# A four-layer graph kernel on eight cores: x3 of six pairs turned by blocks through DRAM, low part out of SBUF

## The chip, the cores and the metric

The kernel runs on the eight cores of one Trainium2 chip, each with 16 of the 128 graphs and all the weights. The metric is device microseconds of the slowest core, from its first instruction to its last with what lies around them. Nothing passes between the cores.

## What is computed

Four graph layers, each followed by an addition and a layer norm over 256 features, for 128 graphs of 128 nodes:

```python
x = _layernorm(x + _L0_gnn_ref(x, adj, L0_gnn_W))                  # relu([x, adj @ x / degree] @ W.T)
x = _layernorm(x + _L1_gnn_ref(x, adj, nodemask, Wqk, Wv))         # softmax over nodes of q . (adj @ k), times v
x = _layernorm(x + _L2_gnn_ref(x, adj, W1, b1, gamma, beta, W2, b2))  # two hypergraph convolutions, relu and norm between
x = _layernorm(x + _L3_gnn_ref(x, adj, Wv, bv, aw, ab, Wk, bk))    # three hops over an attention matrix, below

# the last layer, in short
e = leaky_relu(sj[:, None, :] + si[:, :, None] + ab[0], negative_slope=0.2)
T = A * exp(e);  T = T / (sum(T, axis=-1, keepdims=True) + 1e-12)
H = x3 @ Wk[0] + bk[0] + (T @ x3) @ Wk[1] + bk[1] + (T @ (T @ x3)) @ Wk[2] + bk[2]
```

x3 is the input of the last layer, the result of the third norm.

## The kernel before

A core works on its 16 graphs as 8 pairs. Every step of a pair is a task, such as `project:3` (the task `project` of pair 3), and each engine runs its tasks in an order written out by hand in a text: `PE_ORDER`, `DVE_ORDER`, `ACT_ORDER`, `POOL_ORDER` and `SP_ORDER` (the DMA queue of SyncE). The pairs are interleaved, a few stages apart. In `PE_ORDER` the number behind the `@` is the PSUM bank of the product. Buffers in SBUF are units of a few sizes, and the texts `UNIT_SPLIT`, `UNIT_MIDDLE` and so on say in which place each pair's buffer lies; `free` makes a task wait for the readers of the buffer that held the place before. An engine that waits for a semaphore holds everything that stands behind it in its own order. TensorE, VectorE (DVE), ScalarE (ACT), GpSimd (POOL) and SyncE (SP) run side by side.

Products in full precision are made of three fp32r products: each operand is split into a high part, rounded by ScalarE, and a low part, the difference, by VectorE or GpSimd. `three` (lines 719 to 723) issues high by high, high by low, low by high. So the groups of lines 721, 722 and 723 hold nearly all the matmuls.

What bears on the change:

- The third norm of a pair is `sum_x3` (VectorE), `stats_x3` and `moments_x3` (VectorE), `root_x3` (GpSimd), `make_x3` (ScalarE, line 1049). It leaves x3 with nodes on the partitions. The products of the last layer need it turned, with features on the partitions. `flip_x3` turns it on TensorE: four transposes of 128x128 into one bank (`turn_features`, line 741; `flip_x1` shares that line). `round_x3T` (ScalarE, line 1039) rounds the bank to the high part, and `split_x3T` (VectorE, line 1237) subtracts for the low part.
- `hop_two_a` and `hop_two_b` read the split x3T, then `bias_scores`, `spread_scores`, `sum_edges` (ScalarE, line 1140: the score of the row added as a bias, Identity), `leak_edges` (VectorE, line 1384: max of the edge and 0.2 of it), `exp_edges` (ScalarE, line 1146), `weigh_edges` (VectorE, line 1391, with the adjacency in `adj_c`), `invert_rows`, `norm_rows`, `flip_edges`, `hop_one`, `hop_zero`, `sum_out`, the last norm and `store`.
- `load_rows` issues four copies under one semaphore: `vectors` (15 KB), and `b1`, `b2` and `ab`, each broadcast from DRAM to all partitions. `make_scores` (TensorE, line 771), `mask_w`, `weigh_w2` and `bias_x2` wait for all four.
- TensorE starts with `neighbors:0`, `self:0`, `mixer:0`; the first loads are `wb`, `xT:0`, `wa`, `adjT:0`.
- At the end pair 7 is finished graph by graph: `zero_a`, `zero_b`, `sum_a`, `sum_b`, `make_a`, `make_b`.

Of the kernel before, what the change touches and what calls it, by code (L numbers as in the profile page):

```python
# [12 lines left out]
P = 128  # L13
# [10 lines left out]
    neighbors:0@0 self:0@1 mixer:0@2 aggregate:0@3 mixer:1@4 neighbors:1@5 mixer:2@6 self:1@7 aggregate:1@0 neighbors:2@2  # L24
    mixer:3@4 self:2@3 aggregate:2@1 self:3@5 mixer:4@6 make_g:0@2 neighbors:3@4 make_scores:0@0 self:4@7 neighbors:4@1
    flip_x1:0@3 self:5@0 neighbors:5@4 keys:0@6 flip_x1:1@2 aggregate:3@1 aggregate:4@3 weigh:0@4 mixer:5@6 mixer:6@1
    mixer:7@3 neighbors:6@5 neighbors:7@4 keys:1@7 flip_x1:2@6 aggregate:5@2 values:0@1 values:1@3 keys:2@5 flip_x1:3@4
    flip_x1:4@2 weigh:1@0 weigh:2@6 aggregate:6@7 keys:3@5 keys:4@0 flip_x1:5@4 weigh:3@2 spread:1@6 weigh:4@5 self:6@7
    keys:5@0 gather_w:1@2 values:2@6 weigh:5@4 values:3@5 values:4@7 make_mean:0@0 spread:3@2 values:5@1 mix:0@3 self:7@4
    mix:1@0 hidden_a:0@3 hidden_b:0@2 gather_w:3@0 aggregate:7@3 flip_x1:6@0 hidden_b:1@2 flip_h_b:0@6 flip_h_a:0@5  # L30
    hidden_a:1@3 keys:6@0 values:6@4 mix:2@3 weigh:6@2 flip_h_b:1@5 spread:5@0 project:0@6 flip_x1:7@2 hidden_a:2@3 mix:3@5
    gather_w:5@0 keys:7@6 hidden_b:2@2 weigh:7@3 hidden_b:3@0 convolve:0@7 flip_h_b:2@5 flip_h_a:1@6 flip_h_a:2@1
    hidden_a:3@2 mix:4@3 spread:7@7 mix:5@5 values:7@2 hidden_b:4@0 gather_w:7@7 hidden_a:4@3 hidden_b:5@5 flip_x3:0@7
    project:1@6 flip_h_a:3@1 flip_h_a:4@3 hop_two_b:0@0 flip_h_b:3@4 flip_h_b:4@2 hop_two_a:0@7 mix:6@6 hidden_a:5@1
    spread_scores:0@3 mix:7@4 project:2@2 flip_h_b:5@1 flip_h_a:5@3 hidden_b:6@5 hidden_b:7@6 hidden_a:6@0 hidden_a:7@7
    flip_edges:0@4 convolve:1@2 convolve:2@1 flip_h_b:6@3 flip_h_a:6@0 project:3@5 project:4@7 flip_x3:1@6 flip_h_b:7@2
    flip_h_a:7@1 project:5@3 project:6@0 flip_x3:2@5 hop_two_b:1@7 convolve:3@2 hop_two_a:1@6 hop_two_a:2@1
    spread_scores:1@3 convolve:4@0 hop_one:0@5 hop_two_b:2@2 convolve:5@4 convolve:6@3 spread_scores:2@6 flip_edges:1@7
    project:7@0 flip_x3:3@5 flip_x3:4@4 hop_one:1@1 flip_x3:5@2 hop_two_a:3@3 hop_two_a:4@6 hop_two_b:3@7 hop_two_b:4@0
    hop_two_a:5@5 spread_scores:3@4 spread_scores:4@1 convolve:7@2 hop_two_b:5@3 flip_edges:2@7 flip_x3:6@4 hop_zero:0@0  # L40
    spread_scores:5@6 hop_zero:1@1 hop_two_b:6@2 hop_two_a:6@7 flip_x3:7@4 flip_edges:3@0 flip_edges:4@6 hop_one:2@3
    spread_scores:6@5 flip_edges:5@1 hop_two_a:7@4 hop_one:3@0 hop_two_b:7@2 hop_zero:2@7 spread_scores:7@5 flip_edges:6@3
    hop_zero:3@6 hop_one:4@1 hop_one:5@0 flip_edges:7@2 hop_zero:4@4 hop_one:6@7 hop_one:7@5 hop_zero:5@3 zero_a:7@6
    hop_zero:6@1 zero_b:7@0"""

DVE_ORDER = """
    split_wb:0 split_first_a:0 split_first_b:0 count_edges:0 split_wa:0 invert_count:0 count_edges:1 split_xwb:0
    sum_degree:0 invert_count:1 make_dn:0 count_edges:2 invert_count:2 make_dn:1 invert_degree:0 add_x1:0 split_xwb:1
    count_edges:3 invert_count:3 make_dn:2 sum_degree:1 split_xwb:2 count_edges:4 sum_degree:2 invert_count:4 make_dn:3
    count_edges:5 invert_count:5 stats_x1:0 invert_degree:1 moments_x1:0 invert_degree:2 add_x1:1 add_x1:2 count_edges:6  # L50
    invert_count:6 sum_degree:3 copy_scores:0 split_xwb:3 stats_x1:1 invert_degree:3 moments_x1:1 make_dn:4 count_edges:7
    sum_degree:4 split_g:0 split_xwb:4 split_x1T:0 invert_count:7 invert_degree:4 split_xwb:5 sum_degree:5 stats_x1:2
    moments_x1:2 invert_degree:5 add_x1:3 reduce_w:0 add_x1:4 make_dn:5 split_x1T:1 make_dn:6 make_dn:7 split_xwb:6
    stats_x1:3 split_xwb:7 moments_x1:3 stats_x1:4 moments_x1:4 add_x1:5 split_x1T:2 sum_degree:6 sum_degree:7 stats_x1:5
    moments_x1:5 invert_degree:6 reduce_w:1 split_x1T:3 split_x1T:4 reduce_w:2 mask_w:1 reduce_w:3 max_w:1 split_x1T:5
    reduce_w:4 invert_w:1 add_x1:6 sum_x2:0 sum_x2:1 stats_x2:0 stats_x2:1 reduce_w:5 moments_x2:0 moments_x2:1 mask_w:3
    mask_w:5 max_w:3 center_w2:0 invert_degree:7 stats_x1:6 split_zT:0 moments_x1:6 invert_w:3 split_zT:1 scale_a:0
    scale_b:0 sum_x2:2 sum_x2:3 stats_x2:2 stats_x2:3 split_x1T:6 moments_x2:2 moments_x2:3 add_x1:7 scale_a:1 scale_b:1
    split_h_a:0 split_h_b:0 stats_x1:7 stats_h:0 moments_x1:7 moments_h:0 reduce_w:6 split_zT:2 max_w:5 split_bias:0
    split_h_b:1 stats_h:1 scale_projected:0 moments_h:1 invert_w:5 split_x1T:7 scale_a:2 sum_x2:4 split_zT:3 stats_x2:4  # L60
    sum_x2:5 scale_b:2 stats_x2:5 moments_x2:4 moments_x2:5 reduce_w:7 stats_h:2 sum_x3:0 split_h_b:2 stats_x3:0 mask_w:7
    scale_a:3 scale_b:3 max_w:7 moments_h:2 moments_x3:0 split_zT:4 invert_w:7 split_zT:5 stats_h:3 split_h_a:1 split_h_a:2
    moments_h:3 scale_a:4 scale_b:4 sum_x2:6 sum_x2:7 stats_x2:6 stats_x2:7 moments_x2:6 moments_x2:7 split_x3T:0
    scale_projected:1 split_h_a:3 split_h_a:4 stats_h:4 split_h_b:3 moments_h:4 bias_scores:0 split_h_b:4 scale_a:5
    scale_b:5 leak_edges:0 split_zT:6 split_xw2:0 split_zT:7 stats_h:5 scale_projected:2 moments_h:5 split_h_b:5 split_h_a:5
    weigh_edges:0 invert_rows:0 scale_a:6 scale_b:6 scale_a:7 scale_b:7 sum_x3:1 sum_x3:2 stats_x3:1 split_h_b:6
    moments_x3:1 split_h_a:6 stats_x3:2 scale_projected:3 moments_x3:2 stats_h:6 stats_h:7 moments_h:6 moments_h:7
    scale_projected:4 split_h_b:7 split_x3T:1 split_h_a:7 scale_projected:5 scale_projected:6 split_x3T:2 sum_x3:3
    bias_scores:1 stats_x3:3 split_edgesT:0 split_xw2:1 sum_x3:4 leak_edges:1 stats_x3:4 weigh_edges:1 moments_x3:3
    invert_rows:1 moments_x3:4 split_hop:0 bias_scores:2 sum_x3:5 split_xw2:2 sum_x3:6 stats_x3:5 leak_edges:2 moments_x3:5  # L70
    stats_x3:6 split_edgesT:1 moments_x3:6 scale_projected:7 split_x3T:3 split_x3T:4 weigh_edges:2 invert_rows:2 split_hop:1
    split_x3T:5 bias_scores:3 bias_scores:4 split_xw2:3 split_xw2:4 sum_x3:7 leak_edges:3 leak_edges:4 split_edgesT:2
    stats_x3:7 weigh_edges:3 moments_x3:7 invert_rows:3 bias_scores:5 split_x3T:6 sum_out:0 split_xw2:5 leak_edges:5
    stats_out:0 weigh_edges:4 weigh_edges:5 invert_rows:4 invert_rows:5 sum_out:1 moments_out:0 stats_out:1 bias_scores:6
    moments_out:1 split_x3T:7 split_edgesT:3 split_xw2:6 leak_edges:6 split_hop:2 weigh_edges:6 split_edgesT:4
    split_edgesT:5 split_hop:3 invert_rows:6 bias_scores:7 split_xw2:7 sum_out:2 stats_out:2 split_edgesT:6 moments_out:2
    leak_edges:7 sum_out:3 weigh_edges:7 stats_out:3 invert_rows:7 moments_out:3 split_hop:4 split_hop:5 split_edgesT:7
    sum_out:4 stats_out:4 moments_out:4 split_hop:6 split_hop:7 sum_out:5 stats_out:5 sum_a:7 moments_out:5 sum_out:6
    stats_out:6 make_a:7 moments_out:6 sum_b:7 make_b:7"""

ACT_ORDER = """
    round_wb:0 round_first_a:0 round_first_b:0 round_wa:0 round_adjT:0 round_adjT:1 round_xwb:0 scale_inc:0 round_wv:0
    scale_inc:1 round_xT:1 copy_mixer:0 round_xT:2 round_adjT:2 copy_mixer:1 round_mixer:0 round_mixer:1 scale_inc:2
    scale_agg:0 round_xwb:1 round_xT:3 round_adjT:3 relu_x1:0 copy_mixer:2 scale_inc:3 round_mixer:2 round_two:0 round_xwb:2
    copy_mixer:3 scale_inc:4 round_adjT:4 scale_inc:5 scale_agg:1 round_xT:4 scale_agg:2 make_x1:0 relu_x1:1 relu_x1:2
# [159 lines left out]
def ranks():  # L245

    found = {}
    for name, tasks in TOGETHER.items():
        for order in (PE_ORDER, DVE_ORDER, ACT_ORDER, POOL_ORDER):
            mine = [word.split("@")[0] for word in order.split() if word.split(":")[0] in tasks]  # L250
            found.update({(word.split(":")[0], int(word.split(":")[1])): n + 1 for n, word in enumerate(mine)})
    return found


RANK = ranks()
SHARED = {task: name for name, tasks in TOGETHER.items() for task in tasks}

# [1248 lines left out]
```

## Time and profile before

| what | before |
|---|---|
| time, median of 3 runs | 216.16 us (213.69 to 217.08) |
| the profiled execution: its time | 216.44 us |
| the profiled execution: span of its slowest core (core 6) | 214.7 us |
| spans of the eight cores | 209.5 to 214.7 us |
| TensorE busy on core 6 | 200.2 us, 93% of the span |
| VectorE, ScalarE, GpSimd busy | 157.3, 144.4, 123.2 us |
| DMA | 14.62 MB, 10,261 packets |

The time is that of the whole execution; the span is from the first to the last instruction of a core, and everything read from the trace lies in it. A matmul's busy time covers its way through the array, and one begins before the last has ended; their pace is the distance of their starts.

### The profile page before, as it was taken

What the parts mean: (1) busy time and instruction counts of PE and PEld (TensorE: products, weight loads), DVE (VectorE), ACT (ScalarE), POOL (GpSimd) and SP (SyncE); (2) the same over time, 40 slices, a digit from 0 to 9 for tenths busy, and PEclk for the clock granted to TensorE, in tenths of its full rate; (3) what the DMA queues carried; (4) which work ended last, traced back from release to release, by engine and by line L of the source; (5) the groups of instructions that cost most, each with busy time, mean ns of one, the idle gap of its engine ahead of it and who ended that gap; (6) DMA issues with size and microseconds to landing.
All of it is one profiled execution on the core that took longest, in us unless ns stands there. A gap on an engine that the chain in (4) does not pass through costs nothing.

```text
span 214.7 us, 4754 instructions; the slowest of 8 cores (209.5 to 214.7 us)
## 1 busy us (share of the span) xinstructions
PE 200.2 (93%) x1536; PEld 192.8 (90%) x1536; DVE 157.3 (73%) x526; ACT 144.4 (67%) x330; POOL 123.2 (57%) x233
## 2 busy tenths in 40 slices
PE   4789949999999999999999999999999999999980
PEld 4679949999999998999889997999999999999970
DVE  1546618478566668999999999995997897775372
ACT  3597835899974287994784983672588779663412
POOL 3299919898999894875581574376244224030233
PEclk9999985999999999999999999999999999999997
DMA  4999889547520000000000000000000003101103
GB/s 116 261 308 256 71 179 280 181 127 186 127 52 3 2 0 5 0 0 0 3 2 0 3 2 5 24 0 0 5 24 19 8 24 102 52 29 71 49 3 147
DMA packets 10261, 14.62 MB, mean 68 GB/s; under 512 B 1398, under 2 KB 5884, under 8 KB 10236
## 3 DMA queue, kind: packets, MB, share of 16 engines
q1 hardware_dynamic: 10236, 14.31, 24.7%
q8 instruction: 13, 0.21, 0.4%
q14 instruction: 12, 0.10, 0.2%
HBM read 12.21 MB, written 2.10 MB: 67 GB/s over the span
## 4 chain that ended last, share of the span: by engine, by line
PE 82%; DMA 9%; SPq 3%; POOL 1%; DVE 1%; issue 1%; ACT 0%; POOLq 0%
PE bank L721 22%; PE bank L722 21%; PE bank L723 21%; DMA ab_all<-in_ab 6%; PE bank L897 3%; PE bank L837 3%; PE bank L878 3%; PE bank L741 3%; DMA units_middle<-in_w 3%; SPq L557 1%; PE bank L948 1%; PE bank L941 1%; PE bank L966 1%; POOL units_split_half L627 1%; PE bank L771 1%; PE bank L868 1%
## 5 line engine op out<-in xcount | busy, mean ns | idle before, releaser
L721 PE MATMUL bank<-w_hi,units_split 128*128 128x256 f32 (+1 forms) x160 | 52.3, 327 | 2.4 <-DVE w_lo L1196 1.5
L722 PE MATMUL bank<-w_lo,units_split 128*128 128x256 f32 (+1 forms) x160 | 49.9, 312 | 0.0
L723 PE MATMUL bank<-w_hi,units_split 128*128 128x256 f32 (+1 forms) x160 | 49.8, 311 | 0.0
L1237 DVE TENSOR_TENSOR units_split<-bank,units_split 128x512 fp32r<-128x512 f32 x40 | 27.2, 686 | 13.4 <-ACT units_split L1039 12.6
L721 PEld LDWEIGHTS bank<-w_hi,units_split 128*128 128x128 f32 x160 | 31.4, 196 | 4.0 <-DVE w_lo L1196 1.7
L723 PEld LDWEIGHTS bank<-w_hi,units_split 128*128 128x128 f32 x160 | 31.3, 196 | 1.4
L722 PEld LDWEIGHTS bank<-w_lo,units_split 128*128 128x128 f32 x160 | 31.5, 197 | 1.0
L1049 ACT ACTIVATE units_middle<-units_middle,offset,rstd 128x256 f32<-128x256 f32 x48 | 25.9, 600 | 9.3 <-POOL offset L660 9.1
L655 POOL TENSOR_TENSOR mean_minus<-moments,minus_one 128x2 f32<-128x2 f32 x31 | 6.2, 199 | 42.4 <-DVE moments L1260 42.4
L1039 ACT ACTIVATE units_split<-bank 128x512 fp32r<-128x512 f32 x40 | 23.5, 599 | 9.5 <-PE bank L723 6.1
L657 POOL TENSOR_TENSOR rstd<-variance_eps,minus_half 128x2 f32<-128x2 f32 x39 | 27.2, 697 | 3.1
L721 PE MATMUL bank<-units_split,units_split_half 128*128 128x256 f32 x64 | 18.7, 292 | 0.0
L721 PE MATMUL bank<-wk_hi,units_split 128*128 128x256 f32 x64 | 18.3, 286 | 0.0
L1252 DVE BATCH_NORM_STATS2 stats<-units_middle 128x6 f32<-128x256 f32 x48 | 17.5, 412 | 1.0 <-POOL units_middle L681 1.0
L723 PE MATMUL bank<-wk_hi,units_split 128*128 128x256 f32 x64 | 18.1, 283 | 0.0
L722 PE MATMUL bank<-units_split,units_split_half 128*128 128x256 f32 x64 | 18.0, 282 | 0.0
L722 PE MATMUL bank<-wk_lo,units_split 128*128 128x256 f32 x64 | 18.0, 281 | 0.0
L723 PE MATMUL bank<-units_split,units_split_half 128*128 128x256 f32 x64 | 18.0, 280 | 0.0
L633 POOL TENSOR_TENSOR units_split<-units_middle,units_split 128x512 fp32r<-128x512 f32 x8 | 10.3, 1288 | 7.9 <-ACT units_split L1058 7.9
L1049 ACT ACTIVATE y_out<-y_out,offset,rstd 128x256 f32<-128x256 f32 x14 | 7.6, 596 | 9.5 <-POOL offset L660 9.5
L1346 DVE SCALAR_TENSOR_TENSOR units_wide<-bank,dn_col,b_all 128x512 f32<-128x512 f32 x16 | 11.3, 746 | 1.6 <-PE bank L723 1.4
L721 PEld LDWEIGHTS bank<-units_split,units_split_half 128*128 128x128 f32 x64 | 12.2, 191 | 0.1
(166 smaller groups left out, 615.7 us busy)
## 6 DMA issues: line engine op xcount, KB each, us to landing
xT_in<-in_nodes_t SPq DMA_DIRECT2D x8, 256.0 KB, 8.9
x_in<-in_nodes SPq DMA_DIRECT2D x8, 256.0 KB, 5.1
out<-y_out SPq DMA_DIRECT2D x7, 256.0 KB, 2.0
adjT_in<-in_nodes_t SPq DMA_DIRECT2D x8, 128.0 KB, 8.1
adj_in<-in_nodes_t SPq DMA_DIRECT2D x8, 128.0 KB, 6.6
masks_in<-in_nodes SPq DMA_DIRECT2D x8, 128.0 KB, 4.8
units_wide<-in_w SPq DMA_DIRECT2D x2, 512.0 KB, 5.2
adj_c<-in_nodes_t SPq DMA_DIRECT2D x8, 128.0 KB, 2.6
```

What stands on the lines that cost most here:

```text
L633: pool.tensor_tensor(flat(of(lo, t)), flat(of(full, t)), flat(of(hi, t)).bitcast(F32), ALU.subtract).then_inc(S[task], 1)
L657: last = pool.tensor_tensor(rstd[:, norm, t.pair], variance_eps[:, norm, t.pair], minus_half[:], ALU.pow)
L721: pe.matmul(dst, rows[0], columns[0], start=start, stop=False)
L722: pe.matmul(dst, rows[0], columns[1], start=False, stop=False)
L723: return pe.matmul(dst, rows[1], columns[0], start=False, stop=stop)
L741: last = pe.transpose(bank[:, at:at + P], src[:, b, c * P:(c + 1) * P], ident[:, :])
L837: last = pe.matmul(bank[:, b * N:(b + 1) * N], of(keysT, t)[:, c, b], of(x1T, t)[:, c, b], start=c == 0, stop=c == FC - 1)
L1039: act.activation(as_row(of(dst, t)), bank_of(source, t)[:, 0:width], ACT.Copy)\
L1049: last = act.activation(x, x, ACT.Identity, bias=offset[:, norm, t.pair, b:b + 1], scale=rstd[:, norm, t.pair, b:b + 1])
L1237: dve.tensor_tensor(as_row(of(lo, t)), bank_of(source, t)[:, 0:width], as_row(of(hi, t)).bitcast(F32), ALU.subtract)\
L1252: last = dve.bn_stats(stats[:, norm, t.pair, b], of(NORMED[norm], t)[:, b])
L1346: dve.scalar_tensor_tensor(of(hidden, t)[:, b], bank_of(product, t)[:, :], dn_col[:, t.pair, b:b + 1], b1_all[:], ALU.mult, ALU.add).then_ ...
```

## The change

Four things are changed, and the orders written anew around them.

1. x3 of pairs 1 to 6 isn't turned by TensorE. `block_x3` (VectorE) transposes it in blocks of 32x32 inside SBUF; eight sends (`send_x3`, SP), one for each of 4 groups of 32 partitions and each graph, write it to a scratch tensor in DRAM in runs of 32 floats, so that the blocks stand in turned order there; `fetch_x3` (SP) waits for them and reads the turned x3 back as one copy of 128x512. `round_x3T` then reads SBUF, and `lower_x3T` (VectorE) subtracts out of SBUF in place of `split_x3T`. Pairs 0 and 7 keep `flip_x3`, `round_x3T` out of the bank and `split_x3T`. Functions of the same form for x1 are there, with no pair named for them.
2. `leak_edges` is gone: `sum_edges` applies Prelu with a slope of 0.2 in place of Identity, and `exp_edges` waits for `sum_edges`.
3. `load_rows` becomes `load_vectors`, `load_ab`, `load_b2` and `load_b1`, each with a semaphore of its own. Their readers wait for the one that they read: `make_scores`, `mask_w`, `weigh_w2` for `vectors`; `copy_scores` for `ab`; `bias_x2` for `b2`; `scale_a` and `scale_b` for `b1`. `load_vectors` stands behind `load_adjT:5`, `load_ab` behind `load_x:1`, `load_b2` and `load_b1` behind `load_adj_c:1`, after the last `load_x`.
4. All orders and places are new. TensorE starts with `mixer:0`, `self:0`, `neighbors:0`, `neighbors:1`; the first loads are `adjT:0`, `wa`, `xT:0`, `wb`. ScalarE starts with `round_adjT:0`, `scale_inc:0`, `round_wa:0`, `copy_mixer:0`, `round_mixer:0`. The number that a wait counts to is now taken from the order of the task's engine, since pairs of one task may come out of turn.

```diff
+BY_BLOCKS = dict(x1=(), x3=(1, 2, 3, 4, 5, 6))
...
+        blocks = dict(x1=unit("x1_blocks", [PAIR, FC, 4, 32]), x3=unit("x3_blocks", [PAIR, FC, 4, 32]))
+        turned = dict(x1=unit("x1T_turned", [FC, PAIR, N]), x3=unit("x3T_turned", [FC, PAIR, N]))
...
+        scratch = {name: nc.dram_tensor(f"{name}_turned", [max(1, len(pairs)), 4, 32, FC, PAIR, 4, 32], F32, kind="Internal").ap()
+                   for name, pairs in BY_BLOCKS.items()}
...
+            def send(name):
+                def go(t):
+                    sp.wait_ge(S["block_" + name], count("block_" + name, t.pair))
+                    there = scratch[name][BY_BLOCKS[name].index(t.pair)]
+                    for a in range(4):
+                        for b in range(PAIR):
+                            sp.dma_start(there[:, :, :, b, a].rearrange("k j c i -> j c k i"), of(blocks[name], t)[32 * a:32 * a + 32, b])\
+                                .then_inc(sent[name][BY_BLOCKS[name].index(t.pair) % 2], 16)
+                return go
+
+            def fetch(name):
+                def go(t):
+                    n = BY_BLOCKS[name].index(t.pair)
+                    free(sp, name + "T_turned", t)
+                    wait_sent(sp, name, t.pair)
+                    sp.dma_start(flat3(of(turned[name], t)), scratch[name][n].rearrange("k j c b a i -> (k j) (c b a i)"))\
+                        .then_inc(fetched[name][n % 2], 16)
+                return go
...
-                load_rows=load("load_rows", None, (vectors[:], vectors_in), (b1_all[:], b1.partition_broadcast(P)),
-                               (b2_all[:], b2.partition_broadcast(P)), (ab_all[:], ab.partition_broadcast(P))),
+                load_vectors=load("load_vectors", None, (vectors[:], vectors_in)),
+                load_b1=load("load_b1", None, (b1_all[:], b1.partition_broadcast(P))),
+                load_b2=load("load_b2", None, (b2_all[:], b2.partition_broadcast(P))),
+                load_ab=load("load_ab", None, (ab_all[:], ab.partition_broadcast(P))),
...
+            def turned_source(name, t):
+
+                if t.pair in BY_BLOCKS[name]:
+                    wait_fetched(act, name, t.pair)
+                    return flat3(of(turned[name], t))
+                act.wait_ge(S["flip_" + name], count("flip_" + name, t.pair))
+                return bank_of("flip_" + name, t)[:, :]
...
-                    last = act.activation(of(edge, t)[:, b], bank_of("spread_scores", t)[:, b * P:(b + 1) * P], ACT.Identity,
-                                          bias=scores[:, t.pair, b, 1:2])
+                    last = act.activation(of(edge, t)[:, b], bank_of("spread_scores", t)[:, b * P:(b + 1) * P], ACT.Prelu,
+                                          bias=scores[:, t.pair, b, 1:2], alpha=SLOPE)
...
+            def block(name):
+                def go(t):
+                    dve.wait_ge(S["make_" + name], t.done())
+                    free(dve, name + "_blocks", t)
+                    dve.transpose(as_row(of(blocks[name], t)), flat(of(NORMED[{"x1": N_X1, "x3": N_X3}[name]], t)))\
+                        .then_inc(S["block_" + name], 1)
+                return go
+
+            def lower_turned(name, hi, lo):
+                def go(t):
+                    dve.wait_ge(S[f"round_{name}T"], count(f"round_{name}T", t.pair))
+                    dve.tensor_tensor(flat3(of(lo, t)), flat3(of(turned[name], t)), flat3(of(hi, t)).bitcast(F32), ALU.subtract)\
+                        .then_inc(S[f"lower_{name}T"], 1)
+                return go
```

The part of SP's order from the last loads on, and the part of VectorE's order from `block_x3:4` to `lower_x3T:4`, after the change:

```
load_x:7 load_adj_c:0 load_adj_c:1 load_b2:0 load_b1:0 send_x3:1 fetch_x3:1 load_adj_c:2 send_x3:2 send_x3:3 fetch_x3:2
fetch_x3:3 load_adj_c:3 send_x3:4 fetch_x3:4 load_adj_c:4 send_x3:5 fetch_x3:5 store:0 send_x3:6 fetch_x3:6 load_adj_c:5
load_adj_c:6 store:1 load_adj_c:7 store:2 store:3 store:4 store_a:7 store:5 store:6 store_b:7

block_x3:4 invert_rows:1 scale_projected:6 lower_x3T:3 bias_scores:2 stats_out:0 moments_x3:5 moments_out:0 split_xw2:1
split_xw2:2 scale_projected:7 split_edgesT:1 sum_x3:6 weigh_edges:2 stats_x3:6 block_x3:5 lower_x3T:4
```

## Rows read from the trace of the kernel before

**Rows 1.** Busy us by stretch, core 6: PE, PEld, DVE, ACT, POOL, PEclk, DMA, GB/s

```profile
40.00:200.00 160.00, 159.97 (x1256) 153.56 (x1255) 130.90 (x419) 114.32 (x256) 92.79 (x171) 1.00 0.11 30
100.00:160.00 60.00, 59.97 (x444) 56.00 (x443) 55.81 (x156) 38.53 (x81) 30.89 (x61) 1.00 0.02 6
```

**Rows 2.** TensorE in order of time, core 6: start, us, instruction, idle before

```profile
30.39 1.42 PE L771 MATMUL bank<-vectors,units_wide 128*128 128x2 f32 x8 [3.02 <-DMA ab_all<-in_ab]
...
32.52 0.56 PE L721 MATMUL bank<-w_hi,units_split 128*128 128x256 f32 x1
...
37.58 0.33 PE L723 MATMUL bank<-w_hi,units_split 128*128 128x256 f32 x1
...
38.55 0.28 PE L721 MATMUL bank<-w_hi,units_split 128*128 128x256 f32 x1
...
39.98 0.28 PE L721 MATMUL bank<-w_hi,units_split 128*128 128x256 f32 x1
```

**Rows 3.** One us of TensorE on core 6: busy, granted clock, DMA share, GB/s

```profile
31.00:32.00 1.00, 1.00 (x6) 0.50 0.98 352
```

**Rows 4.** TensorE in order of time, core 5

```profile
26.91 0.95 PE L771 MATMUL bank<-vectors,units_wide 128*128 128x2 f32 x8
...
28.17 0.36 PE L721 MATMUL bank<-w_hi,units_split 128*128 128x256 f32 x1
...
33.63 0.48 PE L721 MATMUL bank<-w_hi,units_split 128*128 128x256 f32 x1 [1.90 <-POOL units_split L623]
```

**Rows 5.** Spans of three cores and their mean granted clock

```profile
core 5: 211.8 us, clock 0.983
core 6: 214.7 us, clock 0.977
core 7: 210.7 us, clock 0.995
```

**Rows 6.** The chain that ended last, in order of time: start, us, what

```profile
177.88 0.44 PE bank L741 x4
...
207.25 0.70 DVE y_out L1421
```

**Rows 7.** Stretches of core 6: clock, DMA share, GB/s

```profile
134.00:135.00 1.00, 1.00 0.39 129
180.00:186.00 6.00, 1.00 0.24 90
24.00:26.00 2.00, 1.00 0.85 54
```

**Rows 8.** Instructions on two tiles: ns min/median/max, first and last start

```profile
L687 POOL TENSOR_TENSOR units_middle<-units_middle,b_all x8: 1276/1284/1295, 76.8 to 124.7; 128x512 f32<-128x512 f32 x8
...
L532 SPq DMA_DIRECT2D x_in<-in_nodes x8: 327/384/686, 11.9 to 56.9; - x8
```

**Rows 9.** DMA queue, issues by line with us to landing, one issue in time

```profile
q1 hardware_dynamic: 10236, 14.31, 24.7%
...
out<-y_out SPq DMA_DIRECT2D x7, 256.0 KB, 2.0
...
adj_c<-in_nodes_t SPq DMA_DIRECT2D x8, 128.0 KB, 2.6
...
133.02 0.33 SPq L540 DMA_DIRECT2D adj_c<-in_nodes_t  x1
```

**Rows 10.** Groups by line, shapes apart: busy us, mean ns, idle before

```profile
L1237 DVE TENSOR_TENSOR units_split<-bank,units_split 128x512 fp32r<-128x512 f32 x40 | 27.2, 686 | 13.4 <-ACT units_split L1039 12.6 <-ACT units_middle L1073 0.4
...
L1039 ACT ACTIVATE units_split<-bank 128x512 fp32r<-128x512 f32 x40 | 23.5, 599 | 9.5 <-PE bank L723 6.1 <-PE bank L741 2.8 <-PE bank L878 0.2
...
L1140 ACT ACTIVATE units_narrow<-bank,scores 128x128 f32<-128x128 f32 x16 | 4.9, 370 | 0.8 <-PE bank L941 0.8
...
L1384 DVE SCALAR_TENSOR_TENSOR units_narrow<-units_narrow 128x256 f32<-128x256 f32 x8 | 4.2, 530 | 1.0 <-ACT units_narrow L1140 1.0
...
L998 ACT ACT_TABLE_LOAD x1 | 1.3, 1283 | 0.7 <-PEq L1499 0.7
```

## What the change does to the time

> **What bounds the kernel now.** I read the spans of the cores, the busy time by stretch, the matmuls in order of time around the one long stall, the chain of waits, then the groups by line and the DMAs. From 40 to 200 us TensorE is busy 159.97 of 160 us [rows 1], while VectorE in the 60 us from 100 to 160 us is busy 55.8 and ScalarE 38.5. So in the middle every matmul taken away is time won, and VectorE has only 4.2 us of slack in those 60 us: it is the next bound. Ahead of 40 us TensorE is late: `make_scores` waits 3.02 us for `ab_all` [rows 2], the last of the four copies behind `load_rows`; after that the granted clock is 0.50 of full, the 1.2 GHz level [rows 3], and 24 matmuls from 32.52 us on run at half rate: the 23 steps to 37.58 us take 5.06 us, 0.220 each, while the 12 steps from 38.55 to 39.98 us take 0.119 each [rows 2]. On core 5 `make_scores` waits for nothing, but a later wait of 1.90 us is followed by slow matmuls too [rows 4]. The slowest cores (core 6: 214.7 us, clock 0.977) are those with this loss; core 7 shows 0.995 and 210.7 us [rows 5]. After TensorE's last product VectorE starts `sum_out:6` at 207.25 us [rows 6], and 7.4 us of sums, norm and store follow to the end.
>
> The profiled execution took 216.44 us, 1.74 us more than its slowest span of 214.7; the median of the runs is 216.16. I sum against 216.44 and treat the two as one.
>
> **Turns on TensorE that go.** Six `flip_x3` of four transposes each go. Four transposes take 0.44 us in the chain [rows 6], in which TensorE is the whole time the last to finish, so 6 x 0.44 = 2.6 us go. Pairs 0 and 7 keep theirs.
>
> **The stall at `make_scores`.** It now waits for `load_vectors` alone, which stands in SP's queue ahead of `load_ab`, with `b1` and `b2` moved behind `load_adj_c:1`. The broadcasts were expensive: from 24 to 26 us the DMA engines are 85% busy and move 54 GB/s [rows 7]. On core 6 the wait of 3.0 goes. With it goes the slow clock: 24 matmuls at 0.220 against 0.119 is 24 x 0.10 = 2.4 us, and `make_scores` itself took 32.52 - 30.39 = 2.13 us there and 28.17 - 26.91 = 1.26 on core 5 [rows 2, 4], 0.87 more: together 3.3. Lower bound of this gain: nothing, if another early wait takes its place. What the new waits cost: `bias_x2:0` on GpSimd and `scale_a` on VectorE now wait for `b2` and `b1`; these are issued after the last `load_x`, at 56.9 us in the trace, and the first reader runs at 76.8 us [rows 8], so some 20 us hide a load whose like took 2.6 us from issue to landing [rows 9]. Were that cover gone, GpSimd's roots behind `bias_x2:0` would wait.
>
> **The start.** The first product is now `mixer:0`, and `adjT:0` is loaded first. `mixer:0` no longer waits for weights, but `self:0` comes after `copy_mixer`, `round_mixer` and both halves of `round_first` on ScalarE. I take 0, with 2 us to either side: an early wait for an input's split, such as core 5's of 1.90 us [rows 4], could go or come once more.
>
> **Leaking by Prelu.** Eight VectorE instructions of 0.53 us (`leak_edges`, line 1384) go, 4.2 us, and a hand-over between two engines in each pair's chain of edges. The activation takes Prelu for Identity; with the same operands I take the same 0.37 us [rows 10].
>
> **The new work on VectorE.** Six block transposes of 128x512 come. None is in the trace; the nearest row is a subtraction of the same size, 0.69 us [rows 10], which I take: 4.1 us; from 0.37 (the smallest activation of a quarter of the size) to the 1.29 us of GpSimd's sum of that size [rows 8] it would be 2.2 to 7.7 us. The subtraction out of SBUF in place of PSUM costs the same 0.69. So VectorE gains 4.2 and pays 4.1: nothing on balance.
>
> **The way through DRAM.** In place of a turn of 0.44 us and a read of PSUM, x3 of a pair goes: `block_x3` (VectorE), eight sends, a wait on SP, a fetch, `round_x3T` (ScalarE), `lower_x3T` (VectorE). The last send is issued 7 x 0.33 = 2.3 us after the first [rows 9], lands 2.0 us later like a store, the fetch takes 2.6 us like a load of `adj_c` [rows 9], rounding 0.60 [rows 10]: 7.5 us. What hides it: in VectorE's order 26 to 28 instructions lie between `block_x3` and `lower_x3T` for pairs 4, 5 and 6, at 55.8/156 = 0.36 us each [rows 1] some 10 us. For pairs 2 and 3, sent one after the other, 33 lie between, 12 us. Pair 1 has 16, all large ones, which I count like the others. ScalarE waits at `round_x3T`, but has 21 idle us of 60 there [rows 1].
>
> The unknown is the sends. Each pair sends 256 KB in pieces of 32 floats: 2,048 packets of 128 bytes, 128 on each of 16 engines. A load of `adj_c` (128 packets of 1 KB) keeps the engines busy 39% of one us: 0.39 x 16 / 128 = 49 ns a packet. Two stores (256 packets of 2 KB) take 24% of 6 us: 90 ns [rows 7]. A line through both gives 8 ns and 41 ns per KB, so 13 ns for 128 bytes; the upper end is the mean of all packets, 24.7% x 16 x 214.7 / 10,236 = 83 ns [rows 9]. Up to 2.6/128 = 21 ns the issues set the pace. With p ns in us the path is 4.9 + 128p; what VectorE waits is 4(128p - 5.1) + (256p - 7.1) = 768p - 27.5 us in all, less the 4.2 us of slack. So up to 41 ns it costs nothing; I take the line's side, 13 to 41, and no wait that reaches TensorE. Behind SP's new waits (`fetch_x3:k` for its sends, `send_x3:k` for the blocks) stand `load_adj_c:2` to `:7`, whose reader is `weigh_edges`, and the first stores; `send_x3:6` also stands behind `store:0`. Each wait is as long as the path above, and hop products are what waits for it.
>
> By the Trainium skill, "DMA: Bandwidth & Descriptors", section Specifications, a transfer keeps line rate only from pieces of 512 bytes up, and smaller ones are read, modified and written. The two rows above are both over that size, so no row here shows it; it speaks for rival B.
>
> **The sum.** Core 6: 214.7 - 2.6 - 3.0 - 3.3 = 205.8. Core 5 loses its turns and the slow rate: 211.8 - 2.6 - 1.6 (16 matmuls, 0.10 each) = 207.6. Core 7 has nothing but the turns to lose: 210.7 - 2.6 = 208.1 and is now last. With 1.74 outside, 209.8; I forecast 210 us.
>
> **Rivals.**
> A. The DRAM path costs a little: p at 42 to 54 ns, or the queue of SP late by 1 to 2 us for each pair. For it: VectorE's little slack. Against it: TensorE ran 160 us without a gap, so its operands are ready well ahead. 768 x 0.049 - 27.5 - 4.2 = 5.9 us at the 1 KB packet's price: 216.
> B. Slower than before: the packets of 128 bytes cost 60 ns or more, VectorE and ScalarE, in order, stand at `lower_x3T` and `round_x3T` six times, and TensorE runs dry. At 60 ns 768 x 0.06 - 27.5 - 4.2 = 14.4 us: 224; at 83 ns, 242. It decides from 55 ns. For it: the mean packet of 83 ns. Against: that mean holds the crowded start.
> C. Prelu and Exp don't share a table. The one table load took 1.28 us [rows 10]; the new order of ScalarE changes between the two 14 times, 18 us of its 21 idle, and two loads lie in each pair's chain of edges: I put 4 us on it, 214. Against: Copy, Identity, Relu and Exp get by with one load here. By the Trainium skill, "ScalarE activation tables: per-element evaluation and per-set limits", section What a function is on this engine, two functions in different sets are one load apart and two in one set need none; which holds for this pair no row shows.
> D. The start: the reordered loads leave a wait of 2 us on some core and the clock falls again, as on core 5 (16 slow matmuls, 1.6, to core 6's 3.3). 2 + 2 to 3: 214.
>
> **How the numbers follow.** Forecast 0.55 (207 to 213 by itself), A 0.15, B 0.13, C 0.05, D 0.12. A measurement can tell some 2% here, 4.3 us: faster is below 211.8, slower above 220.5. The forecast's case is below 211.8 nine times in ten, 0.50; A and D give 0.05 more: faster 0.55. B is slower, 0.13; the rest 0.32 within. The range runs from 206, the forecast with the start's 2 us gained and the last core a little better, to 220, all of A, C and D, and leaves out B.
>
> **What would show it.** Right: no wait of TensorE on `ab_all`, a clock of 0.99 or more on all cores, 24 fewer transposes of `units_middle`, `lower_x3T` with waits below 1 us in VectorE's groups, sends landing in 2 to 4 us, one table load. Wrong: TensorE idle between 130 and 190 us released by `lower_x3T`'s line, VectorE idle ahead of it by several us a pair, sends that land in 8 us or more (B), more than one table load (C), half a clock before 45 us (D).

## The result, and the profile after

The changed kernel takes 224.86 us (224.24 to 226.28, 4 runs) against 215.22 us before (213.69 to 217.08, 4 runs): a ratio of 1.0447, 95% interval 1.0394 to 1.0501. I had forecast 210. Some executions, of the kernel before and of the others alike, fall into a slower state with a lower clock on a die; all times, ratios and means here leave those out. The runs were taken in groups, each beside the kernel before, whose median lay between 215.2 and 215.8 us. Every core is slower; that answers to [rows 5]:

```profile
core 4: 223.1 us, clock 0.967
...
core 7: 217.2 us, clock 0.979
```

The busy time by stretch of core 4, which answers to [rows 1] (columns as there), says where: TensorE, without a gap before, is busy 70.53 of the 80 us from 120 to 200. Single microseconds of the same view stand below: TensorE stands idle from 134, 158 and 171 us on for 2.4 to 2.8 us each, and after each the granted clock is 0.50, the 1.2 GHz level; two of the three are shown.

```profile
120.00:140.00 20.00, 17.47 (x114) 16.05 (x113) 16.82 (x46) 9.17 (x19) 6.86 (x13) 0.92 0.15 28
140.00:160.00 20.00, 18.11 (x147) 17.64 (x146) 14.04 (x36) 10.05 (x20) 7.30 (x16) 1.00 0.34 60
160.00:180.00 20.00, 16.66 (x114) 16.52 (x115) 14.89 (x54) 12.81 (x35) 7.57 (x18) 0.83 0.32 64
180.00:200.00 20.00, 18.29 (x153) 17.94 (x152) 13.46 (x53) 14.44 (x40) 2.55 (x8) 1.00 0.30 89
134.00:135.00 1.00, 0.07 (x1) 0.00 (x0) 0.00 (x0) 0.04 (x1) 0.00 (x0) 1.00 0.33 127
137.00:138.00 1.00, 1.00 (x6) 1.00 (x6) 1.00 (x4) 0.87 (x4) 0.00 (x0) 0.50 0.02 8
160.00:161.00 1.00, 0.09 (x1) 0.12 (x1) 0.69 (x1) 0.97 (x5) 0.00 (x0) 0.78 0.00 0
161.00:162.00 1.00, 1.00 (x5) 1.00 (x6) 0.51 (x4) 1.00 (x4) 0.00 (x0) 0.50 0.00 0
```

Added up over such single microseconds from 120 to 206 us, core 4 loses 9.45 us idle (1 less the busy time) and 4.82 us to the clock (busy time times 1 less the granted clock); on core 4 before, the same sums were 0.05 and 0. The other cores lose 8.5 to 12.3 us in the same two ways. The waits (engine, tile and line <- releaser: us in total, times, longest) name the chain: ScalarE at `round_x3T` (L1122) waits for the fetch, VectorE at `lower_x3T` (L1363) for ScalarE, TensorE for VectorE. L997, `spread_scores`, hangs on the same chain: `bias_scores` stands behind `lower_x3T:1` in VectorE's order.

```profile
PE bank L772 <- DVE units_split L1363: 6.4, 3, 2.8
PE bank L772 <- DVE units_split L1497: 3.1, 1, 3.1
...
PE bank L997 <- DVE scores L1460: 2.5, 1, 2.5
...
ACT units_split L1122 <- DMA units_middle<-x_turned: 15.3, 4, 5.4
...
DVE units_split L1363 <- ACT units_split L1122: 12.4, 4, 3.7
```

Two ways in order of time: pair 2, whose sends and fetch share SP with those of pair 3, up to TensorE's start at 160.91 us, and pair 4, from the block transpose at 162.02 us on:

```profile
142.22 0.70 DVE L1356 STREAM_TRANSPOSE units_middle<-units_middle 128x512 f32<-128x512 f32 x1
...
142.95 11.88 SPq L577 DMA_DIRECT2D x_turned<-units_middle  x16
154.93 2.48 SPq L586 DMA_DIRECT2D units_middle<-x_turned  x2
...
159.41 0.63 ACT L1122 ACTIVATE units_split<-units_middle 128x512 fp32r<-128x512 f32 x1 [5.36 <-DMA units_middle<-x_turned]
...
160.07 0.69 DVE L1363 TENSOR_TENSOR units_split<-units_middle,units_split 128x512 fp32r<-128x512 f32 x1 [3.67 <-ACT units_split L1122]
...
160.91 0.55 PE L772 MATMUL bank<-w_two_hi,units_split 128*128 128x258 f32 x1 [2.80 <-DVE units_split L1363]
...
162.02 0.71 DVE L1356 STREAM_TRANSPOSE units_middle<-units_middle 128x512 f32<-128x512 f32 x1 [0.36 <-ACT units_middle L1105]
...
162.76 5.16 SPq L577 DMA_DIRECT2D x_turned<-units_middle  x8
169.34 0.33 SPq L586 DMA_DIRECT2D units_middle<-x_turned  x1
...
172.47 0.63 ACT L1122 ACTIVATE units_split<-units_middle 128x512 fp32r<-128x512 f32 x1 [2.54 <-DMA units_middle<-x_turned]
...
173.13 0.69 DVE L1363 TENSOR_TENSOR units_split<-units_middle,units_split 128x512 fp32r<-128x512 f32 x1 [2.46 <-ACT units_split L1122]
...
173.97 0.36 PE L772 MATMUL bank<-w_two_hi,units_split 128*128 128x258 f32 x1 [2.43 <-DVE units_split L1363]
```

For pair 4, from the end of the block transpose at 162.73 to `lower_x3T` at 173.13 pass 10.4 us, where I had 7.5. Eight sends keep SP 5.16 us; the fetch can go at 169.34, 6.6 us after the first send (I had 4.3), and rounding starts 3.1 us later (I had 2.6). VectorE came to `lower_x3T` 2.46 us before that, 7.9 us after the block, where I had counted on 10. Late by 2.9 on one side, covered 2.1 us less on the other: a wait of 2.5 us. For pair 2 the way is longer still: 17.2 us from the end of its block transpose at 142.92 to `lower_x3T` at 160.07, with sixteen sends on SP ahead of the fetch. VectorE covers 13.5 of them.

The price of one issue stands in the instructions on the tile (count: ns min/median/max, first and last start):

```profile
L577 SPq DMA_DIRECT2D x_turned<-units_middle x48: 569/611/1477, 124.5 to 183.8; - x48
L586 SPq DMA_DIRECT2D units_middle<-x_turned x6: 325/329/546, 132.2 to 185.9; - x6
...
DMA to landing us min/median/max: 1.9/2.0/4.5
```

A send takes SP 0.61 us in the median; the 0.33 that I had from `adj_c` [rows 9] is right for the fetch. The groups by line answer to [rows 10]: the transpose 0.71, the subtraction 0.69, the Prelu activation 0.37, one table load.

```profile
L1356 DVE STREAM_TRANSPOSE units_middle<-units_middle 128x512 f32<-128x512 f32 x6 | 4.2, 706 | 0.5 <-ACT units_middle L1105 0.5
L1363 DVE TENSOR_TENSOR units_split<-units_middle,units_split 128x512 fp32r<-128x512 f32 x6 | 4.1, 690 | 12.4 <-ACT units_split L1122 12.4
...
L1211 ACT ACTIVATE units_narrow<-bank,scores 128x128 f32<-128x128 f32 x16 | 5.0, 372 | 0.1
...
L1088 ACT ACT_TABLE_LOAD x1 | 1.3, 1283 | 0.7 <-PEq L1583 0.7
```

### The profile page after: what moved, and what is told of

It reads as the page before. It is cut to its first block, busy times and chain, and to the rows that moved or that the text cites. A ratio compares the mean times of both kernels' runs of the same rounds, so it can differ in the third digit from the quotient of the medians.

```text
span 223.1 us, 4772 instructions; the slowest of 8 cores (217.2 to 223.1 us)
## 1 busy us (share of the span) xinstructions
PE 201.2 (90%) x1512; PEld 193.6 (87%) x1512; DVE 157.2 (70%) x524; ACT 145.6 (65%) x330; POOL 123.5 (55%) x233
## 4 chain that ended last, share of the span: by engine, by line
PE 54%; DVE 13%; DMA 12%; SPq 11%; issue 4%; ACT 3%; POOL 1%; POOLq 0%; DVEq 0%; ACTq 0%
PE bank L772 14%; PE bank L773 14%; PE bank L774 13%; SPq L577 11%; DMA units_middle<-x_turned 6%; DVE stats L1324 3%; PE bank L893 3%; DMA xT_in<-in_nodes_t 3%; DMA x_turned<-units_middle 3%; PE bank L934 2%; PE bank L792 1%; PE bank L924 1%; DVE units_split L1309 1%; DVE units_middle L1356 1%; ACT units_split L1122 1%
## 5 line engine op out<-in xcount | busy, mean ns | idle before, releaser
L772 PEld LDWEIGHTS bank<-w_hi,units_split 128*128 128x128 f32 x160 | 31.8, 199 | 4.5 <-issue 3.3
L774 PEld LDWEIGHTS bank<-w_hi,units_split 128*128 128x128 f32 x160 | 31.6, 197 | 1.5
L1309 DVE TENSOR_TENSOR units_split<-bank,units_split 128x512 fp32r<-128x512 f32 x34 | 22.9, 682 | 13.8 <-ACT units_split L1095 10.1
L1095 ACT ACTIVATE units_split<-bank 128x512 fp32r<-128x512 f32 x24 | 13.9, 600 | 9.8 <-PE bank L774 8.4
L772 PE MATMUL bank<-w_two_hi,units_split 128*128 128x258 f32 x32 | 10.9, 342 | 6.9 <-DVE units_split L1363 6.4
L772 PEld LDWEIGHTS bank<-w_two_hi,units_split 128*128 128x128 f32 x32 | 7.3, 227 | 7.7 <-issue 7.6
L1122 ACT ACTIVATE units_split<-units_middle 128x512 fp32r<-128x512 f32 x6 | 3.8, 630 | 15.3 <-DMA units_middle<-x_turned 15.3
```

The source lines that it names most:

```text
L772: pe.matmul(dst, rows[0], columns[0], start=start, stop=False)
L774: return pe.matmul(dst, rows[1], columns[0], start=False, stop=stop)
L1095: act.activation(as_row(of(dst, t)), bank_of(source, t)[:, 0:width], ACT.Copy)\
L1309: dve.tensor_tensor(as_row(of(lo, t)), bank_of(source, t)[:, 0:width], as_row(of(hi, t)).bitcast(F32), ALU.subtract)\
```

## The experiments

**e1: all x3 turned on TensorE again**, the rest of the change as it is.

```
-BY_BLOCKS = dict(x1=(), x3=(1, 2, 3, 4, 5, 6))
+BY_BLOCKS = dict(x1=(), x3=())
 PE_ORDER:  flip_x3:1@7 behind hop_two_a:0, flip_x3:2@4 behind hop_zero:0, flip_x3:3@5 behind project:6,
            flip_x3:4@7 behind convolve:6, flip_x3:5@5 behind hop_zero:1, flip_x3:6@1 behind flip_edges:3
 DVE_ORDER: lower_x3T:k is split_x3T:k, no block_x3;  SP_ORDER: no send_x3, no fetch_x3
```

> All eight x3 are turned on TensorE again, the rest of the change stays. Theory (the way through DRAM is late, VectorE and ScalarE stand at lower_x3T and round_x3T, and TensorE, which had come to 127 us 3 us ahead of the kernel before, loses about 15 us after that): 224.9 - 15 + 2.6 for six turns = 209 to 213 us, no wait of TensorE for lower_x3T's successor over 1.5 us, granted clock at 0.95 or more in each stretch from 120 to 200 us. Rival 1 (the new order of the engines itself costs the time, wherever x3 is turned): 219 us or more. Rival 2 (half of it is the waits, the other half the order): 215 to 218.

Measured 214.02 us, ratio to the kernel before 0.9908 (0.9874 to 0.9941). By stretch, on its slowest core, TensorE has no gap:

```profile
140.00:160.00 20.00, 20.00 (x165) 19.54 (x164) 16.71 (x52) 12.91 (x28) 8.04 (x16) 1.00 0.02 8
160.00:180.00 20.00, 20.00 (x173) 20.00 (x172) 15.73 (x58) 15.82 (x42) 6.97 (x19) 1.00 0.11 35
```

So the way through DRAM costs the kernel 10.8 us (224.86 less 214.02), though it takes 2.6 us off TensorE; the new orders with x3 turned on TensorE cost nothing. They gain little either: the mean span over all cores and executions is 211.5 us in e1 and in the kernel before beside it. Only the slowest core of an execution comes earlier, at 212.2 us against 214.0 in the mean, since the cores lie closer together.

**e4: the trips run beside e1**: blocks, 48 sends and six fetches, and nobody computes from them.

```
+TRIPS = dict(x1=(), x3=(1, 2, 3, 4, 5, 6))     # who is sent and fetched; BY_BLOCKS stays empty
+            elif user and user[0] == "x3T_turned":
+                wait_fetched(eng, "x3", user[1])
```

> e1 with the block transposes on VectorE, all 48 sends and the six fetches of the changed kernel running beside it; nothing is computed from what they fetch, no engine waits for it but where a buffer is used again. Theory (the loss is the waiting for the way, not the load that it puts on VectorE, SP or the DMA engines): within 2 us of e1. Rival (contention: the 128-byte packets hold up adj_c and out, or VectorE's 4.1 us are on the path): 5 us or more over e1.

Measured 215.05 us (0.9942, 0.9921 to 0.9963): 1.0 us over e1. The whole load of the trips, with VectorE's 4.1 us and every 128-byte packet, costs about one microsecond. By subtraction the other 9.8 are waiting.

**e5 and e6: the same 48 sends in longer pieces**, 1 KB and 512 bytes. These two leave out the turn: what comes back is the blocks in another order, and the exponent of the edges is scaled by 0.01 to keep it finite.

```
-sp.dma_start(there[:, :, :, b, a].rearrange("k j c i -> j c k i"), of(blocks[name], t)[32 * a:32 * a + 32, b])
+sp.dma_start(flat_there[32 * (2 * a + b):32 * (2 * a + b) + 32],       # e5; e6: 64 rows of half the length
+             of(blocks[name], t)[32 * a:32 * a + 32, b].rearrange("j b c k i -> j (b c k i)"))
```

> The changed kernel with the same 48 sends of 32 KB, each written to DRAM as 32 pieces of 1 KB in place of 256 of 128 bytes (x3T is then not x3 turned but its blocks in another order, and the exponent of the edges is taken at 1/100 to keep it finite). Theory (SP needs 0.61 us for a send because of its 256 pieces, where its other loads need 0.33): SP's median for a send falls to 0.33 to 0.40 us, eight take under 3.2 us, the way is 2 to 2.5 us shorter, and of the 10 us that the waits cost some 4 to 8 come back: 217 to 221 us. Rival 1 (the price is one of each DMA, whatever its pieces): a send stays at 0.57 to 0.61 us, and the time at 223 to 226. Rival 2 (the small packets on the DMA engines are what is slow): a send stays at 0.6 us, but from a send's issue to its landing falls well under 2.0 us, with 218 to 222.

> As e5 with 64 pieces of 512 bytes in a send (the same is left out). Theory (price by pieces): a send between that of e5 and 0.61 us and near e5's, 0.35 to 0.45 us, the time within 2 us of e5. Rival 1 (price by DMA): 0.57 to 0.61 us and 223 to 226.

Measured 212.03 (0.9834, 0.9799 to 0.9869) and 212.38 us (0.9837, 0.9808 to 0.9866). On e5:

```profile
L577 SPq DMA_DIRECT2D x_turned<-units_middle x48: 302/422/1014, 125.3 to 172.1; - x48
...
DMA to landing us min/median/max: 1.5/1.6/2.9
```

e6 shows 303/421/1990 ns and the same 1.6 us. A send is 0.19 us cheaper to issue and lands 0.4 us sooner, and 12.5 to 12.8 us come back, more than the 4 to 8 that I expected: all of the 10.8 that the way cost, and 1.6 to 2.0 us of the turns besides. But 32 and 64 pieces cost the same, which a price by pieces doesn't explain.

**e7: both graphs of a pair in one send**, four sends of 512 pieces; all of x3 is turned.

```
-for b in range(PAIR): sp.dma_start(there[:, :, :, b, a] ..., of(blocks[name], t)[32 * a:32 * a + 32, b])
+sp.dma_start(there[:, :, :, :, a].rearrange("k j b c i -> j (b c) k i"),
+             of(blocks[name], t)[32 * a:32 * a + 32].rearrange("j b c k i -> j (b c) k i"))
-sp.dma_start(flat3(of(turned[name], t)), scratch ...)
+for b in range(PAIR): sp.dma_start(of(turned[name], t)[:, :, b], scratch[name][n][:, :, b] ...)
```

> The changed kernel with both graphs of a pair in one send: 24 sends of 64 KB and 512 pieces of 128 bytes, and each pair's fetch in two. The same bytes and pieces in half the DMAs; x3 is turned in full. Theory (price by pieces): a send takes 0.9 to 1.2 us on SP, four about 4 to 5 us, so little is won: 222 to 226. Rival 1 (price by DMA): a send takes 0.6 us, four 2.4, the way is 2 us shorter: 217 to 221.

Measured 213.13 us (0.9882, 0.9838 to 0.9926), below both of my cases. My theory of a price by pieces falls: 512 pieces cost SP what 256 do. Between these two the price is one of each DMA, and half the DMAs take half the time.

```profile
L576 SPq DMA_DIRECT2D x_turned<-units_middle x24: 581/621/698, 125.6 to 172.5; - x24
...
DMA to landing us min/median/max: 2.3/2.6/4.0
```

Its idle and slow-clock sums from 120 to 206 us, on its slowest core, are 1.85 and 0 us.

**e8: e7 with two more sends a pair**, into memory that nobody reads.

```
+for there, a in [(spare_there, 0), (spare_there, 1)] + [(there, a) for a in range(4)]:
```

> e7 with two more sends of the same form ahead of each pair's four, into memory that nobody reads; the fetch waits for all six. Theory (what decides is how long SP needs to issue a pair's sends, against the time that VectorE's order leaves: e7 with 2.5 us fits, the change with 5.2 us doesn't): each way gets 1.25 us longer, TensorE waits at lower_x3T again in part: 215.5 to 221. Rival (e7 is faster for another cause, such as the order of the bytes in DRAM or the fetch in two halves): 212.5 to 214.5, as e7.

Measured 220.92 us (1.0258, 1.0215 to 1.0301). Six pairs times two issues of 0.62 are 7.4 us, and the time rose by 7.8. That the two come so near is in part luck: a longer way is partly covered, and on e8's slowest core 4.58 us are lost to the slow clock, which e7 does not have. TensorE's waits at `lower_x3T` (L1366 here) and at `spread_scores`, which are 0.3 and 0.7 us in e7, are back, on the slowest core:

```profile
PE bank L775 <- DVE units_split L1366: 4.5, 2, 3.3
...
PE bank L1000 <- DVE scores L1463: 2.5, 1, 2.5
```

With 4, 6 and 8 sends in the way, and the same orders of the engines, the time is 213.1, 220.9 and 224.9 us: the number of sends that SP issues in series is what decides (the eight are of half the size each).

**e14: one send, four fetches**, so that the scattered pieces are on the reading side.

```
+sp.dma_start(scratch[name][n].rearrange("a j b c k i -> (a j) (b c k i)"), as_row(of(blocks[name], t)))
+for k in range(4): sp.dma_start(of(turned[name], t)[32 * k:32 * k + 32] ..., scratch[name][n][:, :, :, :, k] ...)
```

> x3 is turned in full, but the blocks go out as they lie in one send of 256 KB a pair (128 pieces of 2 KB), and four fetches of 512 pieces of 128 bytes each put them in their places. The order of the engines is the changed kernel's. Theory (the way's length decides: one issue of 0.33, landing 2.0, four issues of 0.62, landing 2.6, together 7.4 us and so about 1 us under e7's way): 212 to 213.7, SP's issue of a fetch 0.58 to 0.65 us. Rival (small pieces that are read from DRAM and written to SBUF land later than those that are written to DRAM): the fetches land in 4 us or more, 214.5 or more.

Measured 215.50 us (0.9971, 0.9942 to 1.0000), no better than e7, so the theory misses; but the fetches land in 3.0 us, so the rival's reason doesn't hold either:

```profile
L585 SPq DMA_DIRECT2D units_middle<-x_turned x24: 557/621/926, 127.7 to 177.5; - x24
L575 SPq DMA_DIRECT2D x_turned<-units_middle x6: 325/331/428, 125.6 to 172.8; - x6
```

The price goes with the scattered DMA on either side, 0.62 against 0.33. For pairs 4 and 5 the way did not get as short as I had it: the fetches for pair 5 were issued 4.8 us after its send (164.78 to 169.54), not 2.3. SP waited 4.5 and 4.4 us for these two sends to land, and 1.7 and 2.3 for those of pairs 1 and 6; what makes the difference is open.

**e9 to e13: other orders.** e9 and e12 rearrange the changed kernel for sends of 0.62 us, e10 and e13 do so with e7, e11 with e1; e9 to e11 also move work and loads of the first half.

```
 DVE_ORDER, e12, between block_x3:k and lower_x3T:k, k = 1 to 6:
-13, 21, 24, 16, 16, 15 tasks
+22, 21, 21, 18, 19, 18
```

> The changed kernel, all eight sends as they are, with the orders of the engines from half way on rearranged for sends of 0.62 us: 23, 23, 23, 18, 18, 17 instructions of VectorE's order between block_x3 and lower_x3T of pairs 1 to 6 in place of 13, 21, 24, 16, 16, 15. Theory (the way is too long for the order, not too costly in itself): most of the loss goes, 212 to 218. Rival (the sends hold up something that no order covers): 221 or more.

> e7 with the orders of all engines rearranged for its four sends, from the start of the kernel on. Theory (with the waits gone the turns through DRAM are worth what they take from TensorE, up to 2.6 us, and the early waits can be had in part): 208 to 212. Rival (the inputs' loads set the start and what follows, whatever the order): 212.5 to 214.5, as e7.

> e1 (all x3 turned on TensorE) with the orders of all engines rearranged in the same way. Theory: 2 to 3 us over e10, the six turns of 0.44 us, so 210 to 214. Rival (the way through DRAM gives nothing even where no engine waits for it): equal to e10 within 0.7 us, or under it.

> The changed kernel with its eight sends, and only what comes behind some 100 us rearranged (22, 21, 21, 18, 19, 18 instructions between block_x3 and lower_x3T in place of 13, 21, 24, 16, 16, 15; the loads of the first half as they were). Theory (the way is too long for the order that it was given): the wait of TensorE behind pair 1 goes and the others shrink, 216 to 221. Rival (no order of this kernel has 10 us to spare for each pair, six ways go through one queue): 222 to 226.

> e7 (four sends) with only what comes behind some 100 us rearranged. Theory: e7's remaining 1.5 us of waits in that stage go in part, 211.5 to 213.5. Rival (e7's order is as good): 213 to 215.

(The expectations count the same tasks and call them instructions; a task can be several.) Measured 224.23, 223.3 and 229.72 us for e9, e10 and e11, none of them as hoped. On e9's slowest core the idle and slow-clock sums from 120 to 206 us are 7.60 us, where the change has 14.27. But from 4 to 120 us they are 8.47 against 5.06, and behind TensorE's last product pass 8.8 us against 6.3 (9.7 in e10 and e11). So what the late stage gave back was lost at both ends. One of the early waits of e9:

```profile
52.81 1.13 PE L897 MATMUL bank<-units_middle 128*128 128x128 f32 x8 [3.11 <-issue]
```

e12 took 221.84 us (1.0265, 1.0214 to 1.0317), 3.0 us less than the change and between my two cases; e13 215.34 (0.9980, 0.9958 to 1.0002), 2.2 us more than e7. None of my orders hid eight sends; that no order could is not shown, and no run here issues the sends from two queues.

**e2: the split of `load_rows` alone**, on the kernel before.

```
-load_rows:0 (4 copies, one semaphore)          +load_vectors:0 load_ab:0 load_b2:0 load_b1:0
-pe.wait_ge(LOADED["load_rows"], 16 * 4)        +pe.wait_ge(LOADED["load_vectors"], 16)
```

> The kernel before with load_rows in four loads, at the same place of SP's order; make_scores waits for the vectors alone. Theory (what I forecast for this part): the stall of 1.9 to 3.0 us at make_scores is gone and nothing takes its place, 1.5 to 3 us less than the kernel before, 212.2 to 213.7 against 215.2. Rival (the vectors themselves land late, behind adjT, and are what ended the wait): within 0.7 us of the kernel before, and the same wait in the trace at make_scores.

Measured 216.04 us (1.0007, 0.9981 to 1.0034): nothing. The stall did go: on none of the eight cores does `make_scores` wait now. On core 6, where it was [rows 2], the span of the execution shown is 212.4 us, against 214.7:

```profile
27.96 0.95 PE L773 MATMUL bank<-vectors,units_wide 128*128 128x2 f32 x8
28.77 0.59 PE L776 MATMUL bank<-vectors 128*128 128x2 f32 x4
```

But core 1 has 212.8 against 209.6, and core 0, now slowest with 213.0, waits elsewhere (rows below). Such differences between single executions say little: in the kernel before beside it, core 6 spans anything from 208.6 to 214.8 us, and its mean is 211.6 us there and in e2.

```profile
PE bank L723 <- POOL units_split L625: 3.2, 2, 2.2
...
PE bank L723 <- DVE w_lo L1198: 2.2, 1, 2.2
```

**e3: Prelu alone**, on the kernel before.

```
-ACT.Identity, bias=scores[:, t.pair, b, 1:2])
+ACT.Prelu, bias=scores[:, t.pair, b, 1:2], alpha=SLOPE)     # and no leak_edges
```

> The kernel before with the leak in ScalarE's Prelu and leak_edges gone. Theory: 4.2 us of VectorE go that were off the path, so 0 to 1 us less than the kernel before (214.2 to 215.2), one table load of 1283 ns as before, the activation at 0.37 us. Rival (Prelu and Exp change ScalarE's table by turns): 16 table loads of 1283 ns, 218 or more.

Measured 215.59 us (0.9993, 0.9965 to 1.0020): no difference, with one table load.

## Why the prediction was wrong

**The way through DRAM** is the step that failed, in two terms. I priced each send's issue at 0.33 us, from a load of 128 pieces [rows 9]; a send took 0.61 on SP, and there are eight in series. And I took VectorE's cover as instructions times their mean, 10 us; for pairs 1, 4 and 6 it was 8.2, 7.9 and 7.7. The first alone would have left 0.4 us of wait for pair 4 (10.4 less 10), the second alone none (7.5 against 7.9); together they make 2.5. For pair 2 the issue price alone was enough. Its cover was 13.5 us, more than the 12 that I had. The sum did have sixteen sends ahead of its fetch (the 256p), but at 0.33 us they are 5.3 us, and the way about 10; they took 11.88, and rounding started 4.5 us after the fetch was issued.

**The price of a wait on TensorE** was not in the forecast's range either. I had seen in the start that a slow clock follows a wait [rows 2, 3] and charged it there, but not in rivals A and B, where waits of 2.5 us are followed by the 1.2 GHz level again: a third of core 4's loss, 4.82 of 14.27 us.

**Rival B** had the place right (VectorE and ScalarE, in order, at `lower_x3T` and `round_x3T`, TensorE dry) and by chance the time, 224. Its price was wrong: it decided by packets of 55 ns or more, but the sends landed in 2.0 us and e4 puts the whole load at about 1.0 us. By the Trainium skill, "DMA: Bandwidth & Descriptors", section Specifications, pieces under 512 bytes lose line rate; the trace agrees in direction, landing in 2.0 us with 128 bytes and in 1.6 with 512 bytes and with 1 KB.

**Turns that go**: sized about right, where the way is in time. TensorE is busy 199.7 us in e1 and 197.6 in e7, on the slowest cores. The time shows only 0.9 us of it (213.13 against 214.02, with ratios whose intervals overlap), but the mean span over all cores and executions shows more: against the kernel before of its own group it is the same in e1 (211.5 to 211.5), 1.8 us less in e7 (210.1 to 211.8) and 2.9 less in e5 (209.0 to 211.8), which doesn't finish the turn.

**The stall at `make_scores`**: mis-sized, because I read one execution's cores as if each had a time of its own. I took 6.3 us off core 6 and let core 7 set the end. But which core is slowest changes from one execution to the next, and core 6's mean span is the same 211.6 us with the stall and without (e2). The kernel's time stayed, as in the lower bound that I named: other early waits take its place.

**The start** (rival D): core 4 has its wait of 3.1 us at `split_first_a`'s product (L1497) and a clock of 0.50 after it, yet its idle and slow-clock sums from 4 to 60 us fell from 7.05 to 4.72 us. So the start won 2.3 us there, and 214.6 - 2.6 - 2.3 + 14.2 = 223.9 comes near core 4's 223.1. Over the eight cores of these two executions the mean of the sum fell from 5.5 to 4.1 us; three cores lost.

**Leaking by Prelu** and **the new work on VectorE** were as I took them: 0.37 us and one load (rival C falls), 0.71 and 0.69 us. By the Trainium skill, "ScalarE activation tables: per-element evaluation and per-set limits", section What a function is on this engine, two functions of one set need no load between them; one load of 1283 ns says that Prelu and Exp are such a pair here.

## What to carry to other kernels

A transfer that is cut into many DMAs is in series on its queue before it is in parallel on the DMA engines: take the issue price from a DMA of the same form, or bound it at twice the plain one (0.62 against 0.33 here), and multiply. Measure cover as time between the two instructions on the engine that will wait, not as a count times a mean. Of the versions tried that turn all of x3, e7 (0.9882, 0.9838 to 0.9926) and e1 (0.9908, 0.9874 to 0.9941) beat both kernels, by about 1%. The trip is worth making only with few DMAs; the slowest core then shows hardly more than with the turns on TensorE, the mean core 1.8 us. And a core's span in one execution is no property of that core: a sum that takes it for one, as mine did, needs the same core over several executions.

## What the runs showed of the hardware that I had not expected

SP took 0.33 us to issue a plain DMA (`adj_c` in the kernel before, the fetch, a send of 128 pieces of 2 KB; beside the sends `adj_c` took 0.35 to 0.43), 0.42 us for one of 32 rows in 32 or 64 long pieces (0.30 at the least), and 0.61 to 0.62 us for one scattered in 256 or 512 pieces of 128 bytes, whether the scattered side was written (e7) or read (e14). So the price goes with the form of the DMA: it did not rise from 256 to 512 pieces with twice the bytes, nor from 32 to 64 pieces. What in the form sets it stays open. A DVE transpose of 128x512 by blocks costs what a subtraction of that size does, 0.71 against 0.69 us.
